# Expert outputs scattered to (choice, token) rows, combinations reading plain rows, and a reordered attention opening

## The edit

Expert outputs go to row `choice * T + token` of ys_scratch (unused slots to spare rows behind 2T), by two indirect DMAs per span on GpSimd, six spans behind the gathers. Token numbers become signed and non-zero, and each choice has its own PSUM bank, so that VectorE can work out the row (PLACE) of each slot, in places_of_slots: six operations of 128x78, once per layer, in span 0. The combinations load the rows of a sequence with two plain DMAs of 256 KB on SyncE's queue. In the attention block these loads stand first in the queue; heads 4 to 7 of sequence 0 get a semaphore of their own (qk_second); the loads for the first transposed scores move from ScalarE's queue to SyncE's; and the gated row of sequence 2 is computed within step 0.

```diff
-    c[:, CONST["token"]] = p[:, None] + P * (np.arange(CHOICES) // 2)[None, :] - MIDDLE
+    token = p[:, None] + P * (np.arange(CHOICES) // 2)[None, :] - MIDDLE
+    c[:, CONST["token"]] = token + (token >= 0)
+    c[:, CONST["spare"]] = 2 * T + p[:, None] + P * np.arange(SLOT_TILES)[None, :]
...
-                        ch.link(nc.vector.tensor_scalar(TOKEN[:], INV[:], float(MIDDLE), None, ALU.add))
+                        ch.link(nc.vector.tensor_copy(SECOND[:], INV[1][:]))
+                        ch.link(nc.vector.tensor_tensor(SIGNED[:], INV[0][:], SECOND[:], ALU.add))
+                        ch.link(nc.vector.scalar_tensor_tensor(out=LESS[:], in0=SIGNED[:], scalar=0.0, in1=SIGNED[:],
+                                                               op0=ALU.is_gt, op1=ALU.subtract))
+                        ch.link(nc.vector.tensor_scalar(TOKEN[:], LESS[:], -1.0, float(MIDDLE), ALU.mult, ALU.add))
...
-                        for i in range(SPANS):
-                            sp.wait_ge(y_ready, i + 1)
-                            sp.dma_start(ys_t[:, i * SPAN:(i + 1) * SPAN, :], Y[:, i % OUT]).then_inc(rows_out[i % OUT], 16)
...
+                        def scatter(i):
+                            pool.wait_ge(y_ready, i + 1)
+                            for t in range(SPAN):
+                                at = i * SPAN + t
+                                nc.gpsimd.indirect_dma_start(
+                                    YS, bass.IndirectOffsetOnAxis(ap=PLACE[:, at:at + 1], axis=0),
+                                    Y[:, i % OUT, t, :], None).then_inc(rows_out[i % OUT], 16)
                         for i in range(SPANS):
+                            if i == BEHIND:
+                                pool.wait_ge(placed, 1)
+                            if i >= BEHIND:
+                                scatter(i - BEHIND)
...
+                        for i in range(SPANS - BEHIND, SPANS):
+                            scatter(i)
...
+                        def places_of_slots():
...
-            def on_pool(pool, b, tiles=range(TPB)):
...
+            def load(eng, b):
+                some_wait(eng, added, (b - 1) * TPB)
+                for j in range(2):
+                    rows = slice(j * T + b * S, j * T + (b + 1) * S)
+                    eng.dma_start(by_choice[:, b % 2, :, j, :],
+                                  YS[rows, :].rearrange("(t p) d -> p t d", p=P)).then_inc(fetched[b % 2 * 2 + j], 16)
```

In the scan layer sequences 0 and 1 are loaded ahead of the weights, 2 and 3 behind them, and d + 4 ahead of the store of sequence d; its GpSimd program keeps only the normalisations. The attention block:

```diff
                     def _(sp):
+                        for r in range(2):
+                            load_sums(sp, r)
                         sp.dma_start(FW[:], ffn_w).then_inc(fw_in, 16)
...
+                        for r in range(2, 4):
+                            load_sums(sp, r)
                         sp.wait_ge(rows_in, 64)
...
                         load_keys(sp, 0, range(2))
+                        sp.wait_ge(queries_zeroed, 1)
+                        load_scoret(sp, 0)
                         load_score(sp, 1)
+                        load_sums(sp, 4)
                         store_rows(0)
+                        load_rows(0)
                         load_score(sp, 2)
-                        load_rows(0)
...
+                            if g == 1 and b + 5 < B:
+                                load_sums(sp, b + 5)
...
@@ ScalarE's queue
                         for w in range(2):
-                            store_high(act, w, slice(GH, HA), qk_out[0])
-                            store_low(act, w, slice(GH, HA), qk_out[0])
+                            store_high(act, w, slice(GH, 2 * GH), qk_second)
+                            store_low(act, w, slice(GH, 2 * GH), qk_second)
                         normalise(1, range(TPB))
                         normalise0(2)
-                        act.wait_ge(queries_zeroed, 1)
-                        load_scoret(act, 0)
+                        for w in range(2):
+                            store_high(act, w, slice(2 * GH, HA), qk_out[0])
+                            store_low(act, w, slice(2 * GH, HA), qk_out[0])
...
@@ TensorE
                             unit_score(0, u)
-                        turn0(2)
...
                         turn_x(1)
-                        pe.wait_ge(v_ready, 1)
-                        key_project0(2)
-                        gate_project0(2)
                         for u in range(NT):
                             unit_score(1, u)
...
+                                if s == 0 and u == 0:
+                                    pe.wait_ge(r0_ready, 2)
+                                    turn0(EARLY - 1)
+                                if s == 0 and u == 3:
+                                    key_project0(EARLY - 1)
+                                if s == 0 and u == 6:
+                                    gate_project0(EARLY - 1)
```

More of the change, by code:

```diff
@@ L53 @@
 for _name, _width in (("ident", P), ("before", P), ("ones", P), ("rev", TILES * E), ("newexp", E * TILES),
-                      ("tile0", SPANS), ("iota", P), ("token", CHOICES), ("cos", S), ("sin", S), ("newchunk", S)):
+                      ("tile0", SPANS), ("iota", P), ("token", CHOICES), ("cos", S), ("sin", S), ("newchunk", S), ("spare", SLOT_TILES)):
     CONST[_name] = slice(_at, _at + _width)
@@ L111, in build_macaron @@
         X = sb("X", [P, TILES, D])
-        SLOT = [sb(f"SLOT{j}", [P, TILES], U32) for j in range(2)]
         WT = [sb(f"WT{j}", [P, TILES]) for j in range(2)]
@@ L118, in build_macaron @@
         XS = nc.dram_tensor("xs_scratch", (T, D), F32).ap()
-        YS = nc.dram_tensor("ys_scratch", (SLOT_TILES * P, D), F32).ap()
+        YS = nc.dram_tensor("ys_scratch", (2 * T + SLOT_TILES * P, D), F32).ap()
         x_tok = x.rearrange("(t p) d -> p t d", p=P)
@@ L286, in experts @@
                 TOKEN = sb(n + "TOKEN", [P, SLOT_TILES], U32, inner)
+                SIGNED, LESS, SECOND = (sb(n + s, [P, SLOT_TILES], F32, inner) for s in ("SIGNED", "LESS", "SECOND"))
                 t8 = lambda s: sb(n + s, [P, TILES, E], F32, inner)
@@ L290, in experts, with route @@
                 exp_done = sem(n + "exp_done")
-                route(k, n, loaded, EID, TOKEN, AL, NUM, PR, M, exp_done)
-                run_experts(n, EID, TOKEN, AL, NUM, PR, M)
-        def route(k, n, loaded, EID, TOKEN, AL, NUM, PR, M, exp_done):
+                route(k, n, loaded, EID, (TOKEN, SIGNED, LESS, SECOND), AL, NUM, PR, M, exp_done)
+                run_experts(n, EID, (TOKEN, SIGNED, LESS, SECOND), AL, NUM, PR, M)
+        def route(k, n, loaded, EID, places, AL, NUM, PR, M, exp_done):
+            TOKEN, SIGNED, LESS, SECOND = places
             with ExitStack() as c:
@@ L321, in route @@
                 RK = ps(n + "RK", [P, 2, TILES, E], F32, c)
-                INV = ps(n + "INV", [P, SLOT_TILES], F32, c)
+                INV = [ps(f"{n}INV{j}", [P, SLOT_TILES], F32, c) for j in range(2)]
                 (xn_ready, turned, xt_ready, logits_done, num_ready, choice_ready, ranks_done, route_link,
@@ L505, in _, with run_experts @@
                             for j in range(2):
-                                last = nc.tensor.matmul(INV[:], ROW1[:, t, :, j], TILEX[:, t, :, j],
-                                                        start=(t + j == 0), stop=(t + j == TILES))
+                                last = nc.tensor.matmul(INV[j][:], ROW1[:, t, :, j], TILEX[:, t, :, j],
+                                                        start=(t == 0), stop=(t == TILES - 1))
                         last.then_inc(inverse_done, 1)
-        def run_experts(n, EID, TOKEN, AL, NUM, PR, M):
+        def run_experts(n, EID, places, AL, NUM, PR, M):
+            TOKEN, SIGNED, LESS, SECOND = places
             IN = OUT = 4
@@ L518, in run_experts @@
                 Y = sb(n + "Y", [P, OUT, SPAN, D], F32, c)
+                PLACE = sb(n + "PLACE", [P, SLOT_TILES], U32, c)
+                FAR, USED = (sb(n + s, [P, SLOT_TILES], F32, c) for s in ("FAR", "USED"))
+                SPARE = CT[:, CONST["spare"]]
+                BEHIND = 6
                 KEEP = sb(n + "KEEP", [P, TILES, E], F32, c)
@@ L527, in run_experts @@
                 (x_turned, high_ready, low_ready, w_high, w_ready, g_done, silu_done, u_done, h_ready, y_done, y_ready,
-                 weight_link) = (sem(n + s) for s in (
+                 weight_link, place_link, placed) = (sem(n + s) for s in (
                     "x_turned", "high_ready", "low_ready", "w_high", "w_ready", "g_done", "silu_done", "u_done", "h_ready", "y_done",
-                    "y_ready", "weight_link"))
-                ys_t = YS.rearrange("(i p) d -> p i d", p=P)
+                    "y_ready", "weight_link", "place_link", "placed"))
                 G1, G3, L1, L3 = range(4)
@@ L600, in token_weights @@
                                 ch.link(nc.vector.reciprocal(WT[j][:], SUM[:]))
+                        def places_of_slots():
+                            ch = Chain(dve, place_link)
```

(70 more changed lines are left out.)

22 lines of the change are left out of this document (3 added, 19 removed).

## The computation

```python
x = x + 0.5 * moe(_layernorm(x))       # 8 experts, top 2 of each token
x = x + scan(_layernorm(x))            # gated scan with conv and RMS norm
x = x + 0.5 * moe(_layernorm(x))
x = x + 0.5 * gated(_layernorm(x))     # token shift, r * (relu(k)^2 W_v)
x = x + attention(_layernorm(x))       # 16 heads of 8, causal
x = x + 0.5 * gated(_layernorm(x))

def moe(x):
    mult, sel = _sparse_mixer_routing(x @ gate_w)        # two weights, two experts
    w = jnp.sum(mult[:, :, None] * (sel[:, :, None] == jnp.arange(E)), axis=1)
    h = silu(einsum('th,ehf->etf', x, w1)) * einsum('th,ehf->etf', x, w3)
    return einsum('etf,efh,te->th', h, w2, w)
```

## Where the time went without the edit

| | |
|---|---|
| median of 3 runs | 1200.58 us |
| profiled execution | 1200.07 us |
| its span | 1198.1 us |
| PE busy | 985.3 us (82%) |
| PEld busy | 738.0 us (62%) |
| DVE busy | 817.4 us (68%) |
| ACT busy | 572.5 us (48%) |
| POOL busy | 438.5 us (37%) |
| mean granted TensorE clock | 0.932 |

### Profiler output for the unedited kernel

The page is one execution under the profiler, slowest core; times in us unless marked ns, Lnnn a source line. Parts: engine busy times, 40 slices in busy tenths (PEclk is TensorE's granted clock), DMA queues, the critical chain, the costliest instruction groups (busy, mean ns, idle before and its releaser), DMA issues. The chain is left out here.

```text
span 1198.1 us, 20284 instructions
## 1 busy us (share of the span) xinstructions
PE 985.3 (82%) x6587; PEld 738.0 (62%) x6620; DVE 817.4 (68%) x1652; ACT 572.5 (48%) x1142; POOL 438.5 (37%) x922
## 2 busy tenths in 40 slices
PE   4469999982587863799999746899999898999986
PEld 4369999981234432799999723555555554555555
DVE  6668777752698967677777465876767675776736
ACT  1023333332577861233333353456656565665674
POOL 0064444407777320644443076242534403021111
PEclk9999999995888985799999968999999998999998
DMA  9312222212111000122222135434344242434202
GB/s 293 104 45 54 54 56 55 54 33 64 32 41 42 21 27 10 47 56 54 58 54 54 37 114 140 122 91 129 88 127 140 75 118 77 131 86 132 80 2 71
DMA packets 86519, 91.98 MB, mean 77 GB/s; under 512 B 20624, under 2 KB 57616, under 8 KB 86352
## 3 DMA queue, kind: packets, MB, share of 16 engines
q1 hardware_dynamic: 76248, 70.18, 20.0%
q0 software_dynamic: 9088, 18.63, 6.8%
q10 hardware_dynamic: 1080, 1.87, 0.5%
HBM read 61.01 MB, written 30.67 MB: 77 GB/s over the span
## 5 line engine op out<-in xcount | busy, mean ns | idle before, releaser
L553 POOL DMA_INDIRECT m_XB<-xs_scratch,m_TOKEN x156 | 168.3, 1079 | 283.7 <-PE m_xp L652 147.9
L1573 ACT ACTIVATE a_PT<-a_scoret 128x512 f32<-128x512 f32 x320 | 185.5, 602 | 158.1 <-PE a_scoret L1762 121.7
L1355 DVE TENSOR_REDUCE a_RAW<-a_score 128x4 f32<-128x1024 f32 x128 | 154.9, 1215 | 101.0 <-remote 63.4
L626 ACT ACTIVATE m_G<-m_gp 128x512 f32<-128x512 f32 x156 | 93.6, 600 | 149.4 <-PE m_gp L665 148.2
L581 DVE TENSOR_TENSOR m_H<-m_up,m_G 128x512 f32<-128x512 f32 x156 | 107.3, 688 | 82.5 <-issue 71.8
L718 POOL DMA_INDIRECT c_GB<-ys_scratch,SLOT x128 | 126.4, 988 | 101.1 <-issue 34.8
L1749 PE MATMUL a_score<-a_KPAD,a_Q 128*128 128x512 f32 x320 | 147.3, 466 | 11.0 <-DMA a_KPAD<-qk_scratch 6.8
L1762 PE MATMUL a_scoret<-a_QPAD,a_K 128*128 128x512 f32 x320 | 151.0, 473 | 3.4 <-ACT a_PT L1573 2.7
L682 PE MATMUL m_yp<-W,m_H 128*128 x1248 | 152.2, 275 | 1.9 <-DVE m_H L581 1.9
L682 PEld LDWEIGHTS m_yp<-W,m_H 128*128 128x128 f32 x1248 | 146.2, 192 | 2.2 <-issue 2.2
L193 POOL TENSOR_TENSOR a_ln_m<-a_ln_ST 128x4 f32<-128x4 f32 x20 | 4.2, 208 | 275.2 <-DVE a_ln_ST L162 275.2
(11 more groups left out here) (347 smaller groups left out, 2084.1 us busy)
## 6 DMA issues: line engine op xcount, KB each, us to landing
ys_scratch<-m_Y SPq DMA_DIRECT2D x78, 128.0 KB, 1.8
a_Q<-qk_scratch SPq DMA_DIRECT2D x32, 256.0 KB
a_K<-qk_scratch SPq DMA_DIRECT2D x31, 256.0 KB
qk_scratch<-a_HI SPq DMA_DIRECT2D x28, 256.0 KB, 3.4
a_KPAD<-qk_scratch SPq DMA_DIRECT2D x126, 48.0 KB
a_QPAD<-qk_scratch SPq DMA_DIRECT2D x124, 48.0 KB
WS<-in_w_dram SPq DMA_DIRECT2D x2, 2048.0 KB, 13.0
qk_scratch<-a_LO SPq DMA_DIRECT2D x14, 256.0 KB, 3.8
```

The costliest lines, as they stand in the source:

```text
L553: nc.gpsimd.indirect_dma_start(XB[:, i % IN, t, :], None, XS, bass.IndirectOffsetOnAxis(ap=TOKEN[:, at:at + 1], axis=0)).then_inc(rows_in[ ...
L1355: nc.vector.tensor_reduce(out.rearrange("p o j -> p (o j)"), read, axis=AX.XY, op=ALU.max).then_inc(max_done, 1)
L1573: nc.scalar.activation(PT[:, s % 2, u, :], scoret[u % 2][:], ACT.Exp, scale=SCALE).then_inc(exp_done, 1)
```

## Timing with the edit

Run time went up by 2.9%.

The changed kernel took 1231.54 us (median of 4 runs, 1226.51 to 1235.06) against 1197.88 us (4 runs, 1194.65 to 1200.86): ratio 1.0289, 95% interval 1.0251 to 1.0327. It is slower by 2.9%; 1189 us, and faster, was forecast. Both profiled executions, of 1200.07 and 1235.06 us, lie at the slow end of their runs.

What follows compares the result with a forecast made beforehand. TensorE was taken to set the expert loops' pace, 4.87 us per span. Scan -10.5, attention -4 plus 3, token operations +1.2: about -11, and a little more from GpSimd, gave 1189 us, range 1180 to 1201.

Steps and rivals of the forecast that it cites:

- 4 x (0.95 + 0.30) = 5.0 us against 4.87: Expert loops: four indirect transfers per span on GpSimd against TensorE's period, 0.13 us too much per span, some 4 us over 33 spans.
- the lead of the gathers hides the surplus: Expert loops: gathers run about four spans ahead, expected to absorb the some 4 us of GpSimd's surplus over 33 spans.
- the slower case: Expert loops: transfers of 1.4 us, four need 5.6 us, 24 us too much per layer, 12 hidden: 1213 us; slower, chance 0.13.
- The scan layer: Its opening: plain loads free GpSimd, normalisation begins near 279 (-5.5 us), ScalarE's wait before the second goes (-5 us).
- later start: End of each expert layer: last span leaves by two scatters instead of one plain store, 3 us later, paid twice.
- The attention block: Its opening: head no better, weights queue behind 1 MB of loads; -4 us between score groups, +3 us for the later start.
- third gated row: Attention opening: leaves the stretch between score groups of steps 0 and 1, now about 2 us; less 2 inside step 0: -4 us.
- new vector operations on token numbers: Expert layers: added work on VectorE, about 0.6 us, paid twice, 1.2 us in the sum.

## Afterwards

### Why the prediction was wrong

The prediction was 1189 us; 1231.54 was measured. Expert layer 0 grew by 26.4 us and layer 1 by 23.0, and these two are more than the whole difference of 35.1 us between the profiled executions.

**The main cause.** The scatters doubled GpSimd's indirect transfers in the expert loops from two per span to four, and four take it 5.8 to 5.9 us, while TensorE wants a span's rows every 4.87 us. With the plain store put back, and all the rest of the change kept, the kernel took 1176.4 us. With both scatters kept and one of the two gathers replaced by a plain load it took 1185.1 us, so it is not the scatter as such; and the kernel before with each gather issued twice, without any scatter, took 1251.8 us. What counts is the number of indirect transfers that GpSimd issues.

**The step that failed: "4 x (0.95 + 0.30) = 5.0 us against 4.87".** This is the price of the four transfers of a span on GpSimd, and the term was mis-sized. It took the shorter of the two gathers of a span, 0.95 us, for all four. The longer one, 1.16 to 1.17 us, stood beside it in the trace of the kernel before, and the mean of all gathers in the page before was 1.08 us. In the turns with four transfers (a turn is GpSimd's work for one span) the mean is 1.17 us in layer 0 and 1.15 in layer 1, which makes the surplus 1.02 and 0.92 us per span and not 0.13. The runs show what the rest is: a transfer that begins inside VectorE's conversion of the expert weights, or has the conversion's copy on its end, is held up. Those that began 0.3 to 0.5 us into the 1.23 us subtraction took 1.69 us on the mean, and all of them ended 0.83 to 0.87 us behind its end, whenever they had begun. With the subtraction taken off VectorE the transfers fell to 1.02 and 1.05 us (1204.3 us), and with the 0.70 us copy away too to 0.98 and 0.99 us (1189.1 us). Uncontended, four take 5.15 us, close to what the prediction had put.

The Trainium skill, "SBUF — State Buffer", section "Who interferes with whom", has the rule: VectorE and GpSimd share a pair of ports, a copy in a two-port mode takes it, and an instruction with two SBUF inputs contends with a GpSimd instruction that reads SBUF; whoever comes second blocks. The traces agree for the subtraction (1.69 us) and for the copy (1.27 us), against 0.94 to 1.0 us away from both, and the eight transfers that came just ahead of the subtraction took 1.02 to 1.09 us. That this copy runs in a two-port mode, and that the indirect transfer reads its row numbers from SBUF and is blocked for that reason, is argued and not shown.

**The next step, that the lead of the gathers hides the surplus, was right in kind and too large in size.** The gathers run ahead of TensorE, so rows lie ready before they are used. Four spans of lead, and 12 us hidden in the slower case, were assumed. At 5.89 and 5.79 us per span the surplus over 33 spans is 34 and 30 us, and the layers grew by 25.5 and 21.9 us from first to last output. Without the subtraction it was 16 and 19 us, and they grew by 7.6 and 10.5; without both operations 9 us, and they grew by 1.0 and 0.7. So 8 to 9 us were hidden in each of the six layers. The trace of the changed kernel shows why it was no more: in layer 0 TensorE used a span's rows at most 10.8 us behind the end of their gathers, and 1.6 us once the lead was gone. The 4 us of surplus that were forecast would have been hidden; the size of a transfer is what failed. In the changed kernel the lead was used up by the 15th output of layer 0; up to there the loop ran at its old pace.

**Slower was named, with its condition.** The case that an indirect transfer takes 1.4 us in the loop was put at 1213 us with a chance of 0.13 for slower. Pause included, 1.45 to 1.47 us was measured. The low chance was the error: with 5.0 us of work forecast for a period of 4.87 us, GpSimd was already the limit, and any lengthening beyond what the lead hides went straight into the time. Even that case was 18 us short, as it had 24 us of surplus per layer and 12 of it hidden, and 30 to 34 with 8 to 9 hidden were measured.

**The scan layer was read right and came out better.** Its opening was to save 5.5 us in the first normalisation and 5 us in the second; 4.3 and 5.7 us were measured, the first after a later start that was put at 3 us and was 5 us (the next stage began 7.8 us behind the last output instead of 2.75). The trace divides these 5 us: 1.9 are the rows of the scatters landing later, and 3.1 are GpSimd's drain at the end of the layer, on which all engines wait now that GpSimd works last. The prediction had no term for the drain. The layer as a whole lost 13.3 us.

**The attention block came out at the forecast sum, and partly by luck.** A gain of 4 us less 3 us for the later start was forecast, and 1.0 us was measured. The later start was 5 us here too. And taking the third gated row out of the stretch between the first two score groups did not bring the first of the 32 steps forward: the second group then waits for the stores of heads 4 to 7 and for its load, and it runs at a granted clock of 0.5, where it had 1 before, so that the first exponential comes 20.2 us after the first score matmul, 19.6 before. The 32 steps took 4.1 us less between first and last exponential, but that is within what differs from trace to trace: 390.0 to 396.0 us in the five traces with the new order, 394.5 and 396.5 in the two with the old. With the plain store put back the whole block took 505.2 us in its one trace, against 512.6 to 515.0 in the four traces with scatters and 511.5 and 514.7 in the two with the old order. By these traces the rest of the change gains some 6 to 10 us there, and the scatters ahead of the block take about as much back. Which part of the change brings the gain was not tried.

The new vector operations on token numbers cost about 1 us per layer (the first output of layer 0 comes at 82.37 us, 81.41 before), where 0.6 was forecast. The terms of the forecast add up to a gain of 10.3 us, which it took as about 11.

### What to carry to other kernels

Before work is moved to an engine "with room", add up what one turn of the loop will take on it and hold that against the period of the loop, not against its share of the span: GpSimd stood at 37% and had 4.87 us for 5.8 us of work. Take the mean of a group in the loop where it will run, not its shortest row, and look at which operation of another engine lies beside the long ones. A queue that runs ahead turns a small surplus into a delay that shows only after many turns, so the first turns of a loop say little about its pace. And look at which engine ends a stage: GpSimd's drain cost nothing while it ran 22 us ahead of the layer's last output, and 3.1 us per layer once GpSimd worked last.

### What the runs showed of the hardware

- An indirect transfer of 128 rows of 512 B keeps GpSimd for 0.98 us (gather) or 0.99 us (scatter) on the mean, and 0.30 us pass until the next, when VectorE's weight conversion is away: 1.29 us per 128 rows. Beside the two operations of that conversion single transfers took up to 1.71 us; those that began 0.3 to 0.5 us into its subtraction all ended at one moment, 0.83 to 0.87 us behind the subtraction's end.
- With two scatters as a layer's last work the next stage begins 7.8 us after the last output is started, with one plain store of the same 128 KB 2.75 us. The rows had landed after 4.2 us; the barrier then waited for GpSimd's drain, which took 7.1 us and ended 4.6 us after the last scatter. With one gather per span fewer that drain took 4.9 us, and the next stage began after 5.6 us. What sets its length was not tried.
- TensorE's granted clock fell between the first two score groups (1 is the level of 2.4 GHz, 0.5 that of 1.2 GHz). In the changed kernel TensorE was busy 0.6 of the 6.0 us from 779.7 to 785.7, waiting for the load, and from 784.6 to 794.8 us the clock was 0.5: the whole second group ran at it, busy 9.0 of 9.1 us. In the kernel before TensorE was busy 0.8 of the 3.2 us from 742.6 to 745.8, the clock was 0.5 from 745.8 to 749.2 us, under the gated row's matmuls, and the second group ran at 1. A matmul of the score mask took 0.65 us at the lower level and 0.39 us at the upper, so part of what was left out there came back as slower score matmuls: the second group took 9.1 us to the first exponential, 5.6 before.
